# Residual of a tensor convolution kept in the order of its use and read back through a ring of five blocks

### What is the reference?

```python
x: (8, 512, 512, 16) f32; weight: (512, 512, 16); filters: (3, 3, 16, 16)
def L0(x, weight):                       # M is the 16 x 16 DCT matrix
    Ahat = einsum('Ddc,kc->Ddk', weight, M)
    Xhat = einsum('Ndnc,kc->Ndnk', x, M)
    Chat = einsum('Ddk,Ndnk->NDnk', Ahat, Xhat)
    return einsum('NDnk,kc->NDnc', Chat, M)
x = x + L0(group_norm(x), L0_conv_weight)
x = x + conv3x3(group_norm(x), L1_conv_filters) + L1_conv_bias
```

### Which lines change?

The DRAM tensor has a new order: the 128 rows are those in which the back stage has the residual, and what one row needs of a pair of groups lies in 4 KB without a gap. A pair is kept by two transfers of 64 partitions in pieces of 2 KB, in place of one of 128 partitions with 4 KB each. A block is read back by one transfer of 1 MB, 8 KB a partition, in place of four of 256 KB in pieces of 1 KB. The ring has five blocks: the two of `stage`, and three in `arena`, which is free between the product stage and the convolution; blocks 2, 3 and 4 are issued when the last product is done, and block 5 and later ones when the block five before is added. The operands of the centring, of the forward product and of the residual add follow the new order of the columns, with the same number of elements.

```diff
--- before.py
+++ after.py
@@ -35,6 +35,7 @@
 PAIR_BANKS = 3
 SMALL = 7
 STAGES = 4
+QUADS = 5
 XTS = 8
 REGION_LAG = TH // 2
 HSLOTS = 12
@@ -114,7 +115,8 @@
         a_dram = nc.dram_tensor("a_split", (C, H, 2, H), FP16, kind="Internal").ap()
 
 
-        t_dram = nc.dram_tensor("x_transposed", (P, NG, 2, PAIRS), FP32, kind="Internal").ap()
+        t_dram = nc.dram_tensor("x_transposed", (P, NG // 2, 2, 2, PAIRS), FP32, kind="Internal").ap()
+        t_rows = t_dram.rearrange("(r q) m u g i -> q r m u (g i)", r=2)
 
 
         Z = sb("image", [P, NG, BANK])
@@ -129,7 +131,11 @@
         out_stage = stage[:, :, :, :].rearrange("p a (n b) w -> p (a n) (b w)", n=STAGES // 2)
         a_stage = stage[:, :, :, :].rearrange("p a b w -> p (a b) w").bitcast(FP16).rearrange(
             "p r (s o) -> p r s o", s=2)
+        residual = [stage[:, 0, :, :], stage[:, 1, :, :]]
+        spare = arena[:, 0:2 * (QUADS - 2) * GB * BANK].bitcast(FP32).rearrange("p (a b w) -> p a b w", b=GB, w=BANK)
+        residual += [spare[:, a, :, :] for a in range(QUADS - 2)]
         xt = sb("transposed", [P, XTS, BANK])
+        xt_pairs = xt[:, :, :].rearrange("p (m a) w -> p m (a w)", a=2).rearrange("p m (r x) -> p m r x", r=2)
         con = sb("constants", [P, CONST_N])
         cst = {n: con[:, lo:hi] for n, (lo, hi) in CONST_COLS.items()}
         dct_r = sb("dct_scaled", [P, P])
@@ -174,7 +180,7 @@
         x_in = [sem(f"x_in{i}") for i in range(NG // 8)]
         w_in = [sem(f"w_in{i}") for i in range(NG // 8)]
         a_in = [sem(f"a_in{i}") for i in range(2)]
-        restage_in = [sem(f"restage_in{i}") for i in range(2)]
+        restage_in = [sem(f"restage_in{i}") for i in range(QUADS)]
         stored = [sem(f"stored{i}") for i in range(STAGES)]
         a_kept = [sem(f"a_kept{i}") for i in range(2 * GB)]
         xt_kept = [sem(f"xt_kept{i}") for i in range(XTS // 2)]
@@ -466,6 +472,9 @@
 
 
 
+        def f_rows(g):
+            return xt_pairs[:, g // 2 % (XTS // 2), :, g % 2 * PAIRS:(g % 2 + 1) * PAIRS]
+
         def load_a(sp, k):
 
             for h in range(HALVES):
@@ -477,19 +486,24 @@
 
         def keep(sp, m):
 
-            i = 2 * m % XTS
-            sp.dma_start(t_dram[:, 2 * m:2 * m + 2, :, :].rearrange("p g r i -> p (g r i)"),
-                         xt[:, i:i + 2, :].rearrange("p g w -> p (g w)")).then_inc(xt_kept[m % (XTS // 2)], 16)
+            for u in range(2):
+                part = slice(u * P // 2, (u + 1) * P // 2)
+                sp.dma_start(t_rows[:, :, m, u, :], xt_pairs[part, m % (XTS // 2), :, :])\
+                  .then_inc(xt_kept[m % (XTS // 2)], 16)
+
+        KEPT = 16 * 2
 
         def restage(sp, j):
 
-            for r in range(2):
-                for u in range(2):
-                    sp.dma_start(stage[r * P // 2:(r + 1) * P // 2, j % 2, :, u * PAIRS:(u + 1) * PAIRS],
-                                 t_dram[u * P // 2:(u + 1) * P // 2, GB * j:GB * (j + 1), r, :])\
-                      .then_inc(restage_in[j % 2], 16)
-
-        RESTAGED = 16 * 4
+            sp.dma_start(residual[j % QUADS].rearrange("p g w -> p (g w)"),
+                         t_dram[:, GB // 2 * j:GB // 2 * (j + 1), :, :, :].rearrange("p m u g i -> p (m u g i)"))\
+              .then_inc(restage_in[j % QUADS], 16)
+
+        RESTAGED = 16
+
+        def residual_of(j, i):
+            return residual[j % QUADS][:, i // 2 * 2:i // 2 * 2 + 2, :].rearrange("p a w -> p (a w)")\
+                .rearrange("p (u x) -> p u x", u=2)[:, :, i % 2 * PAIRS:(i % 2 + 1) * PAIRS]
 
 
         Y_EARLY = 3 * NG // 4
@@ -532,14 +546,16 @@
                         sp.wait_ge(f_odd, m + 1)
                         keep(sp, m)
                     for i in range(XTS // 2):
-                        sp.wait_ge(xt_kept[i], 16 * (NG // XTS))
+                        sp.wait_ge(xt_kept[i], KEPT * (NG // XTS))
                     restage(sp, 0)
                     restage(sp, 1)
                     for k in range(2, C):
                         sp.wait_ge(m_product, k - 1)
                         load_a(sp, k)
+                    sp.wait_ge(m_product, C)
                     for j in range(2, NB):
-                        sp.wait_ge(b_sum, GB * (j - 1))
+                        if j >= QUADS:
+                            sp.wait_ge(b_sum, GB * (j - QUADS + 1))
                         restage(sp, j)
                     for j, w0, w1, _ in regions():
                         if following is not None and j in LOAD_AT:
@@ -562,13 +578,13 @@
 
                 def wait_kept(eng, g):
                     if g >= XTS:
-                        eng.wait_ge(xt_kept[g // 2 % (XTS // 2)], 16 * (g // XTS))
+                        eng.wait_ge(xt_kept[g // 2 % (XTS // 2)], KEPT * (g // XTS))
 
                 def f_in(g):
                     return ps[:, g % AHEAD, :].rearrange("p (i r) -> p r i", r=2)
 
                 def f_centred(g):
-                    return xt[:, g % XTS, :].rearrange("p (r i) -> p r i", r=2)
+                    return f_rows(g)
 
                 def f_out(g):
                     return ps[:, AHEAD + g % 4, :].rearrange("p (c w) -> p c w", c=CHUNKS)
@@ -601,9 +617,8 @@
                             pe.wait_ge(f_lo, g - 3)
                         for c in range(CHUNKS):
                             h, r = divmod(c, 2)
-                            rows = slice(r * PAIRS + h * P, r * PAIRS + (h + 1) * P)
                             last = nc.tensor.matmul(ps[:, AHEAD + g % 4, c * P:(c + 1) * P],
-                                                    xt[:, g % XTS, rows], dct_r[:, :], start=True, stop=True)
+                                                    f_rows(g)[:, r, h * P:(h + 1) * P], dct_r[:, :], start=True, stop=True)
                         last.then_inc(f_product, 1)
 
 
@@ -722,7 +737,7 @@
                         nc.scalar.activation(*m_copy(k, 1), ACT.Copy).then_inc(m_act, 1)
 
                     for i in range(XTS // 2):
-                        act.wait_ge(xt_kept[i], 16 * (NG // XTS))
+                        act.wait_ge(xt_kept[i], KEPT * (NG // XTS))
                     for g in range(NG):
                         wait_slot(act, g, b_transposed, b_product)
                         nc.scalar.activation(xt[:, g % XTS, :], ps[:, g % AHEAD, :], ACT.Copy).then_inc(b_copied, 1)
@@ -770,8 +785,10 @@
                     for g in range(NG):
                         j, i = divmod(g, GB)
                         dve.wait_ge(b_product, g + 1)
-                        dve.wait_ge(restage_in[j % 2], RESTAGED * (j // 2 + 1))
-                        nc.vector.tensor_tensor(Z[:, g, :], ps[:, AHEAD + g % 4, :], stage[:, j % 2, i, :], ALU.add)\
+                        dve.wait_ge(restage_in[j % QUADS], RESTAGED * (j // QUADS + 1))
+                        nc.vector.tensor_tensor(Z[:, g, :].rearrange("p (u i) -> p u i", u=2),
+                                                ps[:, AHEAD + g % 4, :].rearrange("p (u i) -> p u i", u=2),
+                                                residual_of(j, i), ALU.add)\
                           .then_inc(b_sum, 1)
                         if g >= 1:
                             stats(g - 1)
```

### What did one profiled run look like?

How to read it: one execution, slowest core, us unless ns; L and a number is a source line. 1 busy time by engine, 2 the same in 40 slices (tenths; PEclk the granted TensorE clock), 3 DMA queues, 4 the chain that set the end, 5 groups by cost and what they waited for, 6 DMA issues and landing times. The chain is left out here.

```text
span 4362.7 us, 99987 instructions
## 1 busy us (share of the span) xinstructions
PE 3762.1 (86%) x43494; PEld 2648.1 (61%) x43494; DVE 2532.3 (58%) x3951; ACT 1820.9 (42%) x2706; POOL 0.2 (0%) x4
## 2 busy tenths in 40 slices
PE   2569988899779997799888997889977999789989
PEld 1256458844568456774478545884567845686459
DVE  5973188713786158741787227861478516873176
ACT  2963147412545136431374214550254413643147
POOL 0000000000000000000000000000000000000000
PEclk9989999999999999999999999999989999999999
DMA  7654268533675256742676436843467425764264
GB/s 191 180 189 153 85 135 263 205 126 101 160 235 204 102 122 188 233 162 97 135 224 215 136 94 150 260 187 115 113 168 238 181 106 127 203 224 154 79 136 158
DMA packets 598902, 712.38 MB, mean 163 GB/s; under 512 B 33040, under 2 KB 463120, under 8 KB 598416
## 3 DMA queue, kind: packets, MB, share of 16 engines
q1 hardware_dynamic: 595856, 705.38, 54.3%
q10 hardware_dynamic: 2560, 0.08, 0.0%
HBM read 420.14 MB, written 285.21 MB: 162 GB/s over the span
## 5 line engine op out<-in xcount | busy, mean ns | idle before, releaser
L620 PE MATMUL banks<-image,arena 128*128 128x512 f16 x6144 | 1327.5, 379 | 11.3 <-DVE image L757 11.3
L620 PEld LDWEIGHTS banks<-image,arena 128*128 128x128 f16 x6144 | 600.5, 98 | 735.8 <-DVE image L757 12.8
L761 DVE COPY image<-banks 128x512 f32<-128x512 f32 x128 | 88.5, 692 | 1173.6 <-PE banks L620 1173.6
L682 PE MATMUL banks<-taps_hi,arena 128*128 128x96 f16 (+2 forms) x9216 | 611.5, 205 | 85.0 <-DVE arena L857 41.1
L647 PE MATMUL banks<-transposed,idct_scaled 128*128 128x512 f32 x1024 | 532.2, 602 | 63.5 <-DVE image L774 59.2
L721 ACT ACTIVATE image<-banks 128x512 f32<-128x512 f32 x128 | 76.4, 597 | 1203.7 <-PE banks L620 1203.7
L682 PEld LDWEIGHTS banks<-taps_hi,arena 128*128 128x128 f16 x9216 | 517.6, 100 | 96.7 <-issue 53.3
L682 PE MATMUL banks<-taps_lo,arena 128*128 128x96 f16 (+2 forms) x4608 | 553.9, 204 | 18.6 <-issue 18.5
L605 PE MATMUL banks<-dct_scaled,transposed 128*128 128x128 f32 x4096 | 545.9, 277 | 0.0
L735 ACT ACTIVATE arena<-image,small 128x512 f16<-128x512 f32 x512 | 413.1, 807 | 240.1 <-PE banks L696 230.7
L605 PEld LDWEIGHTS banks<-dct_scaled,transposed 128*128 128x128 f32 x4096 | 504.1, 194 | 0.3
(11 more groups left out here) (101 smaller groups left out, 4596.8 us busy)
## 6 DMA issues: line engine op xcount, KB each, us to landing
image<-in_x SPq DMA_DIRECT2D x256, 512.0 KB, 7.0
arena<-a_split SPq DMA_DIRECT2D x256, 512.0 KB, 4.1
x_transposed<-transposed SPq DMA_DIRECT2D x256, 512.0 KB, 2.6
stage<-x_transposed SPq DMA_DIRECT2D x512, 256.0 KB, 5.0
out<-stage SPq DMA_DIRECT2D x240, 512.0 KB, 5.1
image<-in_L_conv_weight SPq DMA_DIRECT2D x32, 512.0 KB, 7.5
a_split<-stage SPq DMA_DIRECT2D x64, 256.0 KB, 2.9
out<-stage SPq DMA_DIRECT2D x16, 480.0 KB, 3.1
```

Source lines behind the costliest of these rows:

```text
L620: last = nc.tensor.matmul(bank, a_ring[:, k % 2, c, w_part, o * P:(o + 1) * P], Z16[:, :, c, x_part, k, :], start=(c == 0 and w_part == 0 ...
L682: nc.tensor.matmul(banks[r][:, at * C:(at + hi - lo) * C], h_ring[:, g % HSLOTS, s, u, at_row:at_row + P], t_part[:, r, lo * C:hi * C], st ...
```

### How fast was the old version?

| what | us |
| --- | --- |
| median of three runs | 4368.67 |
| profiled execution, its own time | 4364.45 |
| span of the profile | 4362.7 |
| TensorE busy | 3762.1 (86%) |
| VectorE busy | 2532.3 (58%) |
| ScalarE busy | 1820.9 (42%) |
| L774, residual add, 512 of 680 ns | 347.9 |
| VectorE idle before L774 until a transfer `stage<-x_transposed` ended | 116.3 |

### Faster or slower?

New time over old: 0.9766, so faster.

The changed kernel took 4266.92 us, the median of four runs (4261.77 to 4276.53), against 4369.07 us for the kernel before (four runs). The ratio is 0.9766, with a 95% interval of 0.974 to 0.9791. It is faster by 102 us, where 84 were forecast, and it lies 1.1 us under the lower end of the stated range.

A forecast was written before the change was run, and what follows sets the result against it. The back stage was taken as bound in turn by TensorE (1.298 us a group) and VectorE's 116.3 us of residual waits. Saving 10.4 us an image, 83 for eight (85 from TensorE's side), takes 84 off 4368.67: 4285 us, between 4268 and 4306.

The forecast's parts named there:

- the main cause: Back stage: VectorE stands still 116.3 us in all until a residual block has landed; the change takes that wait away.
- three remedies: Residual transfers in the back stage: larger pieces, one issue for four and five blocks of lead together take VectorE's wait away.
- The lead: Back stage: a ring of two refills only when the block two before is added; five blocks of lead help remove the wait.
- the effect of size: Residual transfers: 1 KB pieces keep DMA 87% busy for 180 GB/s; the forward stage's 4 KB pieces move 212 at 53%.
- TensorE's pace as the new bound: Back stage: without the residual wait, TensorE sets the pace at 1.298 us a group; VectorE, needing about 1.2, keeps up.
- The sum: Eight back stages: 10.4 us saved in the first image, 83 us for eight; 84 us come off 4368.67.
- the gain of the first image's back stage: First image: the back stage ends near 626.6 instead of 636.98, 10.4 us less; taken for all eight images.
- VectorE's early aggregate of the statistics: End of the first back stage: what is left of its delay is counted in the stage's end near 626.6.
- a second way to its sum: TensorE's waits in the back stages: 59.2 + 45.7 us, less about 2.5 us an image, 20 in all, leaves 85.
- The cost of the new keeps: Forward stage: smaller keep pieces cost nothing, as half of the DMA is free and the slots have four pairs of slack.
- The range: Whole kernel: 4285 us predicted, between 4268 and 4306, with chance 0.92 of being faster by over 0.3%.
- The forecast way to a slower kernel: Slow 1 MB transfers and half-width keeps: each of 128 blocks waits 0.5 us longer, costing 64 us, 4433; slower's chance 0.03.

### Why the direction was right and the size too small

**What the main cause is.** The kernel got faster because VectorE no longer waits for the residual: its 116.3 us of waits became none, and the eight back stages fell from 858.4 to 757.2 us. Its wait before (us in total, times, longest):

```profile
DVE image L774 <- DMA stage<-x_transposed: 116.3, 83, 3.3
```

Before, a block of the residual landed too late after its space had come free. In the timeline of VectorE in the second image's back stage before, the last add of a block and the add that waited for its space to be filled again:

```profile
1057.40 0.69 DVE L774 TENSOR_TENSOR image<-banks,stage 128x512 f32<-128x512 f32 x1
...
1065.86 0.69 DVE L774 TENSOR_TENSOR image<-banks,stage 128x512 f32<-128x512 f32 x1 [1.98 <-DMA stage<-x_transposed]
```

In the timeline of SyncE's queue there, the four issues between them:

```profile
1058.12 2.56 SPq L488 DMA_DIRECT2D stage<-x_transposed  x4
```

The add's 0.69 us end at 1058.09, and the space is free; the four issues took 2.6 us, and the next add of that buffer began at 1065.86, 7.8 us after. With two buffers VectorE has the other block to work on meanwhile, about 4.8 us when it is behind. The rest is waiting. Two remedies were tried apart, and each is enough: with the ring of five alone, and the old transfers, the back stages took 757.6 us and the kernel 4266.97; with the new single transfer alone, and a ring of two, 760.2 and 4278.7. The change does both, and its measured 102 us are nearly those of either one.

**What made the round trip long.** The prediction named three remedies: larger pieces than 1 KB, one issue for four, and five blocks of lead. The lead is right, and it is enough alone. That the pieces and the number of issues made the transfers slow is a step that failed: apart, each of them is worth little. With a ring of two, one full-width transfer in large pieces gave back stages of 760.2 us; one full-width transfer in pieces of 1 KB gave 766.8, and four full-width transfers in pieces of 2 KB 765.7, so these two cost 5 to 7 us each. The width is what is left as the cause: four transfers of 64 partitions, with 1 KB pieces, gave 860.1 us, and the same pieces over all 128 partitions, in two transfers, 768.5. The figures from which the prediction read the effect of size (87% busy for 180 GB/s with pieces of 1 KB, 53% for 212 with 4 KB) also differed in width, 64 partitions against 128, and in direction, and it did not separate them. That this did not upset the direction is luck: the one transfer of the change is also a full-width one, and the lead would have sufficed.

From the add that frees a space to the landing of its refill, the median over the blocks was 7.6 us before; with a ring of two it was 4.8 with one full-width transfer in large pieces, 5.3 with one in pieces of 1 KB, 5.7 with four at full width, 7.6 with four at half width, and 5.4 with the last one's pieces over 128 partitions. The half width shows at two places. An issue took 0.62 us for 0.32 to 0.51, so that four half-width issues took 2.55 us, where four at full width took 1.75 and two 0.91. And a packet took 74 ns in the mean for 51 with the same pieces, and in the busiest slice of 1.25 us between 550 and 600 us the transfers moved 287 GB/s, for 381 at full width. No run separates the longer issues from the slower packets.

The Trainium skill, "SBUF — State Buffer", section "Door 1: The DMA port swizzle", says that partitions 0 to 63 reach eight of the sixteen DMA ports of SBUF, as 64 to 127 do, and that a transfer over all 128 reaches all sixteen. The traces agree in the direction, 74 ns a packet for 51 at equal pieces; that ports are the mechanism no run here shows by itself.

**TensorE's pace as the new bound: right.** The forecast had the back stage run at TensorE's 1.298 us a group once the residual is there. It does (eight groups in 10.38 us, late in the first image), and in the kernel after TensorE never waits for VectorE's add.

**The sum: 84 us forecast, 101.2 measured in the back stages.** That the wait would go was right; the sum is the step that put the forecast out of its range. Two of its terms were too small.
- The forecast took the gain of the first image's back stage, 10.4 us, for that of all eight. That stage went from 105.9 to 94.7 us, 11.2 less, but the other seven fell by (101.2 - 11.2) / 7 = 12.9 each. That is 11.6 us missed. The second image's stage, for one, took 108.4 us before. Its round trip was 7.7 us in the median, where the first image's was 7.5; why is not known.
- The forecast ended the stage 84.7 us after its first add, with some delay left from VectorE's early aggregate of the statistics, which stands ahead of the last groups. VectorE needs less than TensorE for a group and had caught up: from the first add to the last statistics it was 83.9 us. That is 0.8 us an image, about 6.5 in all.

The forecast had a second way to its sum: TensorE's waits for a sum and for the last statistics, 59.2 and 45.7 us, less 20 that would stay. It came to the same 85 us and so seemed to confirm it, but two errors in it were hidden. It left out that TensorE's busy time falls with the waits: in the back stages TensorE's idle time fell by 79.2 us (858.4 - 706.3 to 757.2 - 684.3), and its busy time, at equal work, by another 22.0. And of the wait for the last statistics 30.0 us stayed, not 20. That the two ways agreed was chance.

**The cost of the new keeps, put at nothing: right.** A keep is the transfer that writes two centred groups to DRAM. Two transfers of 64 partitions in place of one of 128 raised the DMA share in the first forward stage from 0.53 to 0.78 at the same rate, and the forward stages stayed at 712.4 us for 712.9. The same half width that was dear in the back stage costs nothing here: with eight slots of centred groups in flight, ScalarE waited 0.2 us in all for a keep, and VectorE never did.

**The range.** The stated 4268 to 4306 us lay around a sum that left out some 17 us; 4266.92 lies just under it. The forecast way to a slower kernel, a wait longer by half a microsecond a block, did not come: VectorE waits for no block.

### What carries over to other kernels?

- A ring's wait is the time from free space to landing, less the work on the other blocks. Measure that time in the timeline, from the last use to the next, before costing bytes or rates; here a rate that was high enough (217 GB/s against 202 needed) still left a wait of 116.3 us; more lead removed it all, and a shorter round trip all but 3.8 us.
- When two transfers differ in piece size, count and partitions at once, a busy share doesn't say which matters. Here 64 partitions for 128, with the number of transfers halved, was worth 92 of the 98 us, and sizes and counts alone 5 to 7.
- A stage that repeats has to be summed over its repeats, not from its first; and a stalled engine's busy time shrinks too when the stall goes.

### What did the runs show of the hardware that was not expected?

- The time that SyncE needed for an issue was longer at half the width: 0.62 us for 64 partitions with four pieces of 1 KB each, 0.36 us for 128 partitions with eight pieces of 1 KB each, where the number of pieces is four times as high. The keeps show the same, 0.32 us at 128 partitions before and 0.60 at 64 after. At full width the issues behind the first of a block took longer than it, 0.43 us for 0.32 with four of 2 KB pieces and 0.51 for 0.36 with two of 1 KB pieces.
- TensorE's busy time in the eight back stages was 22 us higher before, at equal work. It was stopped 63 times more often there (58 waits for a sum and 5 for a copy), and in the last image the granted clock was at the lower level, 1.2 GHz, for 3.4 us while it was still at the groups. If the stops account for all of it, that is about 0.35 us a stop. The ends of matmuls are modelled, so this is the price in the profile's terms.
- The convolution, which the change does not touch, took 1169.2 and 1170.5 us in the profiled executions of the two kernels with the old DRAM order, and 1177.9 to 1184.8 in the six with the new one. The longer ones spent more time at the lower of the two granted levels, 1.2 GHz (191 to 215 us of it, against 166 and 171). The two go together; which of them brings the other, and whether the DRAM order has a part in it or the eight single executions fell so by chance, was not tried and stays open. The medians don't settle it: the kernel with both parts of the change and the one with the ring of five and the old order took 4266.92 and 4266.97 us, while the new form with a ring of two took 11.7 us more than the latter, of which 2.6 are in the back stages.
